# A windowed-attention tower on one core: heads' sums turned ahead of the dense pieces, and two steps between transposes and the products that read them

**Profile.** The page is one execution under the profiler, slowest core; times in us unless marked ns, Lnnn a source line. Parts: engine busy times, 40 slices in busy tenths (PEclk is TensorE's granted clock), DMA queues, the critical chain, the costliest instruction groups (busy, mean ns, idle before and its releaser), DMA issues. The chain is left out here.

```text
span 2216.6 us, 39247 instructions
## 1 busy us (share of the span) xinstructions
PE 1930.3 (87%) x11961; PEld 1292.4 (58%) x11961; DVE 1335.1 (60%) x4492; ACT 882.6 (40%) x1964; POOL 790.8 (36%) x1118
## 2 busy tenths in 40 slices
PE   6689999999999999999988768888787279999976
PEld 4235555555555555555554546566555169999973
DVE  2345655666556665566653646867765547777757
ACT  2144444444444444443433224656453123333334
POOL 0012322333223331233321221225667735555556
PEclk7588999999999999999987866988766689999995
DMA  6433442234422444224400224532221477777653
GB/s 161 77 53 47 74 73 55 38 56 73 74 52 48 73 73 74 51 39 59 73 21 14 64 68 88 109 68 60 52 62 38 131 248 230 230 233 226 197 162 124
DMA packets 118724, 207.72 MB, mean 94 GB/s; under 512 B 25396, under 2 KB 51510, under 8 KB 117992
## 3 DMA queue, kind: packets, MB, share of 16 engines
q1 hardware_dynamic: 105000, 183.86, 37.7%
q0 software_dynamic: 10176, 17.09, 2.3%
q10 hardware_dynamic: 3344, 4.26, 0.7%
HBM read 147.63 MB, written 64.66 MB: 96 GB/s over the span
## 5 line engine op out<-in xcount | busy, mean ns | idle before, releaser
L973 DVE CUSTOM_DVE_ANT_0 tower_masked<-seam_sbank,tower_band 128x258 f32<-128x258 f32 (+1 forms) x768 | 346.3, 488 | 154.6 <-PE seam_sbank L593 144.9
L2322 POOL DMA_INDIRECT scratch_yt<-experts_y,experts_rows x190 | 185.8, 978 | 180.8 <-DVE experts_y L2464 150.0
L865 ACT ACTIVATE seam_probT<-seam_tbank 128x384 f32<-128x384 f32 (+1 forms) x384 | 146.9, 434 | 247.5 <-PE seam_tbank L544 246.0
L757 POOL TENSOR_TENSOR tower_glob<-tower_vglob,tower_pglob 128x136 f32<-128x136 f32 x96 | 39.8, 415 | 482.2 <-DVE x L996 277.1
L865 ACT ACTIVATE tower_probT<-seam_tbank 128x384 f32<-128x384 f32 (+1 forms) x384 | 146.4, 433 | 161.2 <-PE seam_tbank L544 159.1
L514 PE MATMUL seam_dbank<-tower_oxT,tower_w 96*128 96x512 f32 x384 | 193.7, 628 | 8.3 <-ACT tower_oxT L902 7.0
L593 PE MATMUL seam_sbank<-seam_k_st,seam_q_st 49*128 49x258 f32 (+1 forms) x768 | 165.5, 425 | 32.6 <-DVE tower_negmax L973 19.0
L2380 PE MATMUL experts_ybank<-experts_w,experts_hid 128*128 128x128 f32 x1520 | 185.1, 275 | 0.0
L2368 PE MATMUL experts_hbank<-experts_zT,experts_w 128*128 128x256 f32 x760 | 181.7, 382 | 1.6 <-ACT experts_zT L2404 1.6
L2380 PEld LDWEIGHTS experts_ybank<-experts_w,experts_hid 128*128 128x128 f32 x1520 | 177.2, 192 | 0.1
L2417 ACT ACTIVATE experts_hid<-experts_hbank,experts_w 128x256 f32<-128x256 f32 x190 | 79.9, 471 | 205.6 <-PE experts_hbank L2368 205.6
(11 more groups left out here) (338 smaller groups left out, 3758.1 us busy)
## 6 DMA issues: line engine op xcount, KB each, us to landing
experts_w<-ew SPq DMA_DIRECT2D x95, 578.0 KB, 4.6
scratch_qk<-seam_qk SPq DMA_DIRECT2D x64, 384.0 KB, 3.6
seam_q_st<-scratch_qk SPq DMA_DIRECT2D x96, 192.0 KB, 8.8
seam_k_st<-scratch_qk SPq DMA_DIRECT2D x96, 192.0 KB, 12.0
experts_rows<-scratch_zs SPq DMA_DIRECT2D x95, 132.0 KB
scratch_kq<-seam_qk SPq DMA_DIRECT2D x8, 1024.0 KB, 4.5
experts_res<-scratch_yt SPq DMA_DIRECT2D x8, 1024.0 KB, 6.8
seam_q_st<-scratch_kq SPq DMA_DIRECT2D x48, 128.0 KB, 4.3
```

Source lines behind the costliest of these rows:

```text
L865: turned.copied(act.activation(probT[slot(u, e)][:, 0:n], bank[:, 0:n], ACT.Exp), ("t", u, e))
L973: scores.copied(dve.tensor_tensor_reduce(masked[:, group % 2, e, at:at + width(i)], bank[:, 0:width(i)], band[:, BAND_AT[i]:BAND_AT[i] + w ...
L2322: pool.indirect_dma_start(out=a["yt"], out_offset=bass.IndirectOffsetOnAxis(ap=rows[q % ZB][:, h, E:E + 1].bitcast(U32), axis=0), in_=y[q ...
```

**Starting point.**

| what | value |
|---|---|
| time, median of 3 | 2227.81 us (2219.63 to 2230.09) |
| profiled execution: its time, its span | 2218.41 us, 2216.6 us |
| busy: TensorE, VectorE, ScalarE, GpSimd | 1930.3, 1335.1, 882.6, 790.8 us |
| 300 to 900 us: TensorE busy, granted clock | 580.5 us of 600, 1.00 |
| 160 to 165 us: TensorE busy, granted clock | 2.69 us of 5, 1.00 |
| 165 to 175 us: TensorE busy, granted clock | 8.88 us of 10, 0.53 |

**Task.**

```python
B, S, D, H, W, L, FF = 8, 512, 192, 12, 128, 2, 768   # head size 16
x = emb[ids]
for l in range(L):
    # per head: keys in a band of +-128 tokens, and token 0 as a global key
    probs = softmax(concat([q @ k[0].T, q @ k_band.T + bias]))
    out = probs_band @ v_band + probs_global * v[0]
    out[token 0] = softmax(q[0] @ k.T) @ v            # the global token sees all
    a = concat_heads(out) @ Wo.T + bo
    x = ln(x + a, g1, beta1)
    x = ln(x + relu(x @ W1.T + b1) @ W2.T + b2, g2, beta2)
h = ln(x, gf, betaf) @ Wc.T + bc
h = h + attention_block(layernorm(h))
h = h + experts(layernorm(h))
```

**Change tried.** Three things move. On TensorE and VectorE the turning of the heads' sums and their gather come ahead of the dense pieces of the step instead of behind them. The transposes of x for the projections (A_XT) come one step earlier, so a step lies between them and the first q/k product. The up products, the down products and the second layer norm come one step later, so a step lies between the transposes of x1 and the first up product. No computation is added or removed.

```diff
-        A_PAD, A_XT, A_QK, A_QG, A_SG, A_NORM = -19, -19, (-18, -17, -16, -15), -13, -10, -9
+        A_PAD, A_XT, A_QK, A_QG, A_SG, A_NORM = -19, -20, (-18, -17, -16, -15), -13, -10, -9
...
-        C_UP, C_DOWN = range(47, 53), range(58, 62)
-        F_STAT, F_NORM, F_FINISH = 63, 65, 66
+        C_UP, C_DOWN = range(48, 54), range(59, 63)
+        F_STAT, F_NORM, F_FINISH = 64, 66, 67
...
             for g in STEPS:
-                for m, p in items(g):
-                    pieces(m, p)
                 quad = quad_at(g, OUT_ROWS)
                 if quad is not None:
                     pe.wait_ge(o_free, quad + 1)
...
                         mm = pe.transpose(bank[:, t * P:t * P + P], oT[:, quad % 2, t * P:t * P + P], ident[:, :])
                     dense.filled(mm, ("rows", quad))
+                for m, p in items(g):
+                    pieces(m, p)
...
-                for m, p in items(g):
-                    pieces(m, p)
                 quad = quad_at(g, OUT_ROWS)
                 if quad is not None:
                     gather(quad)
+                for m, p in items(g):
+                    pieces(m, p)
```

**Effect.** Change in run time: +2.4%.

The changed kernel takes 2279.14 us (median of 4, 2270.77 to 2281.77) against 2225.05 us before (2219.63 to 2230.09): a ratio of 1.024, 95% interval 1.0212 to 1.0268. It is slower by 54 us. The profiled execution has a span of 2269.0 us against 2216.6.

A forecast was written before the change was run, and what follows sets the result against it. TensorE sets the pace in the steady tower: 3.0 us of new waits less 1.9 us ended gives 1.1 us an item, about +15 us over 14 items, less some 3 us: 2240 us, range 2216 to 2262.

The forecast's parts named there:

- What would go: TensorE's waits for the gather, x1T copies and late maxima in the steady tower nearly all end: 1.9 us an item.
- The bare step after the last q/k product: Moving the down products leaves this step bare, exposing 0.84 us for exponentials and 0.96 us for maxima: 1.8 us.
- The step of oT: Where the heads' output is turned, TensorE arrives before the exponentials end: a new wait of about 0.6 us.
- The pgT step: After x1T only small pgT transposes remain; the mask waits for exponentials that start after the x1T copies: about 0.6 us.
- The clock: It fell to 0.53 after the ramp's bare steps; one lone bare step should not do that, but it stretches the range upwards.

**Why the prediction was wrong.**

The prediction was 2240 us, with a range of 2216 to 2262; the measured 2279.14 us lies above it. The main cause of the loss: moving the up and the down products one step later left two pair steps of every item almost bare on TensorE. The step after the last q/k product, where the down product stood, has no dense work; the one where the up product stood has only the small pgT transposes of the global token's probabilities. In such a step TensorE runs into the chain of the pairs themselves, scores to maxima to scores and turned scores to exponentials to mask. That costs twice: the waits (4.4 us an item instead of 2.2, of which 0.63 and 0.68 us stand in two other steps), and in many items a fall of TensorE's clock to 1.2 GHz behind them. With both products back and only the new order of the heads' sums and the earlier turning of x kept, the kernel took 2205.31 us, 0.7% faster than before; so by the ratios 1.024 and 0.993 the two moves together cost some 70 us of the 2279.14. Each alone does much of the harm: with only the up products late it took 2256.46 us, with only the down products and second layer norm late 2261.19 us. These two losses come to more than the 70 us of both moves together, so neither move is the sole cause.

- **What would go: right.** The prediction gave 1.9 us of waits an item that would end, for VectorE's gather of the heads' sums, for the copies of x1T (the turned x1 that the up products read) and for late maxima. They ended, and with them a small wait ahead of the q/k products and one for transfers: 2.2 us.
- **The bare step after the last q/k product: right, 1.8 us.** It was read from a step of the ramp, the start of the tower, that was already bare (0.84 + 0.96 us), and came back as 0.84 + 0.95 us.
- **The step of oT, where the heads' output is turned: right, 0.6 us.** With the gather's wait gone TensorE reaches this step before its exponentials are done. It waited 0.63 us, and as much with the new order alone.
- **The pgT step, which the up product left: mis-sized, 1.34 us instead of 0.6.** The exponentials behind the x1T copies cost 0.88. Another 0.46 came from VectorE: the maxima stand behind the gather, whose last multiplication took far longer than usual. Timelines of VectorE and of GpSimd in the changed kernel:

```profile
631.49 1.82 DVE L996 TENSOR_TENSOR x<-tower_glob,tower_orec 128x256 f32<-128x256 f32 x1
633.24 0.41 DVE L973 CUSTOM_DVE_ANT_0 tower_masked<-seam_sbank,tower_band 128x258 f32<-128x258 f32 x1
```

```profile
631.22 3.77 POOL L801 TENSOR_TENSOR tower_xb<-tower_xb,seam_rows 128x768 f32<-128x768 f32 x2
```

Its median is 0.43 us; here it took 1.82 us and ended at 633.31 us, 0.2 us after the second of GpSimd's two additions began (633.11). It was slow before as well, 1.12 us, again until 0.2 us after the second addition began (617.49 and 617.27), but a whole up product then lay between it and the next scores. The Trainium skill, "SBUF — State Buffer", section "Who interferes with whom", says that VectorE, with two SBUF inputs, contends with a GpSimd instruction that reads SBUF, over a port pair which is an exclusive lock. This trace agrees in the length and the end of the multiplication; that the additions are the cause is not shown, as no run moved them away.

- **The step of the second v product: missed, 0.68 us.** The prediction had no term for it. The later second layer norm puts its normalisation and the statistics of the first one into neighbouring steps of VectorE, which then reaches the maxima late:

```profile
621.25 1.39 DVE L961 TENSOR_SCALAR x<-x,tower_mv,tower_rstd 128x192 f32<-128x192 f32 x4
...
623.71 1.13 DVE L949 BATCH_NORM_STATS2 tower_st<-x 128x6 f32<-128x192 f32 x4
624.88 0.38 DVE L953 BATCH_NORM_AGGREGATE tower_mv<-tower_st 128x2 f32<-128x6 f32 x4
625.17 0.53 DVE L1028 TENSOR_TENSOR seam_v<-seam_dbank,tower_rows 128x384 f32<-128x384 f32 x1
625.61 0.55 DVE L973 CUSTOM_DVE_ANT_0 tower_masked<-seam_sbank,tower_band 128x386 f32<-128x386 f32 x1
```

With the second layer norm and the down products at their old places no such wait is left (its waits for maxima, 5.9 us in 12 items, are those of the pgT step). The net of the waits was thus 2.2 us an item, not 1.1: 31 us over 14 items, where 15 us were forecast. That alone would have led from 2227.81 to about 2259 us, still inside the range.

- **The clock: the step that failed.** The prediction named the clock's fall in the ramp, judged that one lone bare step would not bring it about, kept it out of the sum and only stretched the range for it. Eight of the 14 items ran into it, 22 us together over a clean 71.5 us; with only the up products late, one bare step an item was enough, in most items. The waits ahead of the falls are short, none over 1 us. That the idle time brings the falls about was shown by giving TensorE work that nobody needs in the bare step. With only the up products late, computing the first of them twice took the kernel from 2256.46 to 2236.6 us and left no half-speed stretch in the steady tower, although TensorE computes 1.82 us an item more. In that pair the clock was the whole loss: an item without a fall took as little as 69.0 us, against 69.3 before. With the first down product computed twice the changed kernel went from 2279.14 to 2266.71 us, and no fall was left from 300 to 1100 us. There the falls behind the pgT step went too, though that step waited as before: no fall came in the steady tower without a wait ahead of it, but what decides in which items the clock falls stays open.

The Trainium skill, "TensorE: Matmul & The Clock Gate", section "A second HAM failure mode: psum-queue depth-cycling", tells of another kernel in which short idling of TensorE between groups of matmuls makes the clock swing between its two levels, and its section "HAM oscillation — how this bites in real kernels" prices a half-speed stretch at half its length. This case agrees with both: the waits were 0.46 to 0.95 us, and with only the up products late 68 us at half speed went with a tower that ended 33 us later.

The rest of the span's growth, 3.6 us after the tower, lies within the scatter of the traces: from the last turning of the heads' sums to the end the kernel before takes 992 us, the changed one 996, and the five experiments 994 to 1002.

**What to carry to other kernels.**

A piece of work on the engine that sets the pace also hides the small chains beside it; before moving one, look at what is left in the step it leaves, and find in the trace a step that is already bare: here it gave the wait to a hundredth of a microsecond. If the same stretch also shows the granted clock falling, put the fall into the sum, at half the length of the half-speed stretch. How often it comes is a chance and not a certainty: here it came in eight of 14 items, and the stretches were at most 7 us long, against 17 us in the ramp of the kernel before, so the ramp gave the sign and an upper bound, not the size. A change of several moves should be taken apart: here the new order of the heads' sums, with the earlier turning of x, was a gain of 0.7%, and the later up and down products turned it into a loss of 2.4%.

**What the runs showed of the hardware that was not expected.**

- With only the up products late, two waits of 0.88 and 0.50 us, with the mask's two matmuls in between, were followed by a stretch at half the clock (0.66 over 15 us), although TensorE had been busy for 15.45 of the 16 us before them. In the changed kernel with its first down product computed twice, such waits of 0.88 and 0.46 us were followed by none from 300 to 1100 us.
- More work made the kernel faster: with only the up products late, 1.82 us of repeated product in each item, in the place of 1.34 us of waiting, gave back 20 us (2256.46 to 2236.6).
- A VectorE multiplication of 0.43 us took 1.82 us beside an addition of GpSimd, and ended 0.2 us after GpSimd's next addition began.
